# A transformer layer with routed experts on eight cores: how gate rows reach all partitions, how the routing is computed, and when weight chunks are split

## The chip, the cores and the metric

The kernel runs on the 8 cores of one Trainium2 chip, with no exchange between cores. The metric is the device time of the slowest core, in microseconds (us); lower is better. TensorE is called PE below, VectorE DVE, ScalarE ACT, GpSimd POOL, and SyncE SP, as in the profile.

## The reference, cut to what matters

```python
x = x + linear_attention(layernorm(x)) @ Wo.T + bo      # 4 sequences of 1024 tokens, 256 channels
h = layernorm(x)
scores = sigmoid(h @ gate_w.T)                          # 16 experts, 4 groups of 4
sc = scores + bias_e
group_scores = top_k(sc.reshape(T, 4, 4), 2)[0].sum(-1) # sum of the two best of each group
# the two best groups stay, the others' scores become 0; the 4 best experts of what is left
topk_w = scores[topk_idx]
topk_w = topk_w / (topk_w.sum(-1, keepdims=True) + 1e-20) * 2.5
combine = zeros(T, 16).at[topk_idx].add(topk_w)
routed = sum over e of combine[:, e] * (relu(h @ up_w[e].T) ** 2) @ down_w[e].T     # 128 hidden each
shared = (relu(h @ shared_up.T) ** 2) @ shared_down.T                               # 512 hidden
x = x + routed + shared
```

## The kernel before, in words

Each core owns 512 tokens (half a sequence). It reads the other half as well, for the sums over keys. Matmuls that need accuracy run as three products of fp32r parts: an operand is split into a high part (a copy with rounding, by ACT) and a low part (the difference, by DVE or POOL).

The first half of the span is the layernorm, the keys and queries, the attention state, and the projection that gives x1, the residual stream. After it come the second layernorm, the gate logits and the experts. All 16 experts are computed for all tokens, and each token's weight for an expert (0 for most) multiplies the hidden values. The 512 shared hidden units and the 16 experts form CH = 20 equal chunks of 128 hidden units: chunks 0 to 3 are shared (SHARED = 4), chunk j from 4 on is expert j - 4. For a chunk, `up(j)` (L482, matmuls at L466) makes 128 x 512 hidden values in one of four banks of PSUM (HID_BANKS, L37), in 6 matmuls of 512 columns. `down(j)` (L495, matmuls at L510) adds the chunk's contribution to two banks (DOWN_BANKS, 5 and 6), again in 6 matmuls. Between them:

- for shared chunks ACT does relu, square and the high part (`relu` L622, `square` L628), and DVE the low part (`y_low` L946);
- for an expert DVE does two operations (`weigh` L928: L939 multiplies relu(hid) with the gate row, L943 multiplies again with relu(hid)), ACT makes the high part (L639), and DVE the low part.

DVE does the whole routing first (`route_scores`, `route_group`, `route_pick`, L875 to L926), then the four `y_low` of the shared chunks, then `weigh(4)`, `weigh(5)`, `y_low(4)` and so on.

The hidden values lie as hidden unit x token, so `weigh` needs the gate weights of an expert as a row over 512 tokens, the same in all 128 partitions. The routing gives them as token x expert (`r_root`). So PE transposes them (`g_turn` L453, into bank 7, GATE_BANK), ACT copies 16 x 512 out (`g_out` L650) and stores it to `g_dram` by a DMA of its own queue (L655). SP waits for that store (L256) and reads rows back with `partition_broadcast` (`g_load` L252), in five loads (G_LOADS L40: expert 0 alone, 1 to 3, 4 to 7, 8 to 11, 12 to 15), 256 KB for each expert.

The order on each engine is written out by hand, and semaphores alone connect engines:

- PE, L544 to L565: 6 warm matmuls, the first half of the tokens for chunks 0 and 1, a transpose of the second half, chunk 2, both halves of the gate logits (`gate` L431, L440), the second half of chunks 0 to 2 (EARLY = 3), then `up(3)` to `up(6)`, `down(0)`, `g_turn`, `down(1)`, `up(7)`, `down(2)`, `down(3)`, and from there `up(s)` and `down(s - 4)` in turns.
- ACT, L657 to L722: `f_split_hi(j)` (L606, L608) makes the high part of the weights of chunk j. Chunk 0 is split before the exponents of the keys (`k_exponent` L589), chunks 1 to 5 at later places of the attention, and chunk j + AHEAD (6) in the loop, after `square(j)`. So chunks 6 and 7 are split behind `square(0)` and `square(1)`. `g_out` stands behind `square(2)`.
- POOL, L1032 to L1077: `f_split_lo(j)` (L1041, L1043) makes the low part of chunk j when its high part is there. Chunk 0's stands before the softmax work on the queries (L1069), all others behind it.
- SP, L263 to L274: weight loads of two chunks (512 KB) into four slots (`f_load` L243). Load n from 4 on waits until both chunks of load n - 4 have their low parts. Eight loads, then the first three `g_load`, two weight loads, two `g_load`, and the output.

`g_turn` waits until the weights are done and until ACT has read chunk 3 out of bank 7 (L456). `up(8)` is the first that needs a bank read by `weigh`: it waits for `weigh(4)` (L487). `up(7)` waits for `gT_out` (L492). `down(0)` waits until ACT has copied the transposed x1 out of banks 5 and 6 (L498).

The waits around `weigh` and around the loads of gate rows:

```python
for n, (lo, _) in enumerate(G_LOADS):     # L935, in weigh(j), e = j - SHARED
    if e == lo:
        dve.wait_ge(g_spread[n], 16)
...
if n == 0:                                # L255, in g_load(n)
    sp.wait_ge(g_saved, 16)
if lo >= 2 * GB:
    sp.wait_ge(weighed, hi - 2 * GB)
```

Of the kernel before, what the change touches and what calls it, by code (L numbers as in the profile page):

```python
# [36 lines left out]
HID_BANKS, Y_BANKS, DOWN_BANKS = (0, 3, 4, 7), (1, 2), (5, 6)  # L37
GATE_BANK = 7
SLOTS, PER_LOAD = 4, 2
G_LOADS = ((0, 1), (1, 4), (4, 8), (8, 12), (12, 16))  # L40


def layer_kernel(nc, x, weights, rows, columns, identity, masks, out):
# [16 lines left out]
    with ExitStack() as ctx:  # L60
# [45 lines left out]
        k_sum = sb("k_sum", [P, KC, 4])  # L106
        r_score = sb("r_score", [P, OWN, E])
        r_pick = sb("r_pick", [P, OWN, E])
        r_half = sb("r_half", [P, 2, OWN * EG, 2])
        r_pair = sb("r_pair", [P, OWN * EG, 3])  # L110
        r_group = sb("r_group", [P, 2, OWN, EG])
        r_above = sb("r_above", [P, OWN * EG, 2, EG])
        r_list = sb("r_list", [P, OWN, E + 4])
        r_best = sb("r_best", [P, OWN, 8])
        r_left = sb("r_left", [P, OWN, E + 4])
        r_sum = sb("r_sum", [P, 2, OWN])
        r_root = sb("r_root", [P, 1, OWN, E])
        r_exp = sb("r_exp", [P, OWN, 2, E])


# [106 lines left out]
        @block.sync  # L227
        def _(sp):
            own = x[0:TOK, :].rearrange("(p t) c -> p t c", t=OWN)
            other = x[TOK:SEQ, :].rearrange("(p t) c -> p t c", t=OWN)  # L230
            sp.dma_start(x_tok[:, 0:2, :], own[:, 0:2, :]).then_inc(x_in[0], 16)
            sp.dma_start(x_tok[:, 2:4, :], own[:, 2:4, :]).then_inc(x_in[1], 16)
            sp.dma_start(raw_k[:], weights[:, 0:PIECE]).then_inc(k_in, 16)
            sp.dma_start(x_tok[:, 4:6, :], other[:, 0:2, :]).then_inc(x_in[2], 16)
            sp.dma_start(x_tok[:, 6:8, :], other[:, 2:4, :]).then_inc(x_in[3], 16)
            sp.dma_start(raw_q[:], weights[:, PIECE:2 * PIECE]).then_inc(q_in, 16)
            sp.dma_start(col_c[:], columns).then_inc(columns_in, 16)
            sp.dma_start(row_c[:], rows.partition_broadcast(P)).then_inc(rows_in, 16)
# [12 lines left out]

            def g_load(n):  # L252

                lo, hi = G_LOADS[n]
                if n == 0:  # L255
# [4 lines that stand above are left out]
                sp.dma_start(g_slots[(lo // GB) % 2][:, lo % GB:lo % GB + hi - lo, :],  # L260
                             g_dram[lo:hi, :].partition_broadcast(P)).then_inc(g_spread[n], 16)

            for load in range(8):  # L263
                f_load(load)
            for n in range(3):
                g_load(n)
            f_load(8)
            f_load(9)
            g_load(3)
            g_load(4)  # L270
            for c in range(KC):
                sp.wait_ge(summed, c + 1)
                sp.dma_start(out[c * P:(c + 1) * P, :], out_chan[:, c, :]).then_inc(stored, 16)
            sp.wait_ge(stored, 16 * KC)  # L274

        @block.tensor
        def _(pe):
# [175 lines left out]
            def g_turn():  # L453
                pe.wait_ge(weight_done, 1)

                pe.wait_ge(*hid_read(HID_BANKS.index(GATE_BANK)))  # L456
                for t in range(OWN):
                    mm = pe.transpose(bank[0:E, GATE_BANK, t * P:(t + 1) * P], r_root[:, 0, t, :], ident)
                mm.then_inc(gT_full, 1)

            def up_product(j, tokens):
                n = 0
# [19 lines left out]
            def up(j):  # L482
# [5 lines left out]
                if HID_BANKS[j % len(HID_BANKS)] == GATE_BANK:  # L488

                    pe.wait_ge(gate_exp, 1)  # L490
                    if j >= len(HID_BANKS):
                        pe.wait_ge(gT_out, 1)  # L492
                up_product(j, slice(0, TOK)).then_inc(hid_full, 1)

            def down(j):  # L495
                if j == 0:

                    pe.wait_ge(x1T_out, KC)  # L498
                passes = [(w_hi, y_hi), (w_lo, y_hi), (w_hi, y_lo)]
                order = [(n, c) for n in range(3) for c in range(KC)]  # L500
                if j == CH - 1:
# [42 lines left out]
                x1_turn(c)  # L544
            f_turn(0)
            warm(6, GATE_BANK)
            up_by_half(0, range(EARLY - 1))
            f_turn(1)
            up_by_half(0, range(EARLY - 1, EARLY))
            for h in range(2):  # L550
                gate(h)
            up_by_half(1, range(EARLY))

            for j in range(EARLY, 2 * SHARED - 1):
                up(j)
            down(0)
            g_turn()
            down(1)
            up(2 * SHARED - 1)
            for j in range(2, SHARED):  # L560
# [7 lines left out]
        def _(act):  # L568
# [80 lines left out]

            def g_out():  # L650
                act.wait_ge(gT_full, 1)
                a.activation(g_chan, bank[0:E, GATE_BANK, :], ACT.Copy).then_inc(gT_out, 1)

                act.wait_ge(gT_out, 1)
                act.dma_start(g_dram, g_chan).then_inc(g_saved, 16)  # L655

            act.dma_start(ident_c[:], identity).then_inc(ident_in, 16)  # L657
            a.preload_act_table_set("natural_log_exp_and_others")
# [29 lines left out]
                o_w_hi, 1)  # L688
            e_out(1)
            xe_copy(0)  # L690
            f_split_hi(1)
            f_split_hi(2)
            for c in range(KC):
                act.wait_ge(qT_full, c + 1)
                a.activation(q_chan[:, c, :], bank[:, QT_BANK[c], :], ACT.Copy).then_inc(qT_out, 1)
            xe_copy(1)
            f_split_hi(3)
            for c in range(KC):
                act.wait_ge(oT_full, c + 1)
                a.activation(o_hi[:, c, :], bank[:, OT_BANK[c], :], ACT.Copy).then_inc(oT_hi, 1)  # L700
            ln_root("o0")
            f_split_hi(4)
            ln_root("o1")
            f_split_hi(5)
            ln_root("f0")
            f_apply(0)
            f_high(0)
# [6 lines left out]
            for j in range(CH):  # L714
# [1 line left out]
                for ahead in ([0], [1], list(range(2, SHARED)))[j] if j < 3 else []:  # L716
                    relu(ahead)
                square(j)
                if j + AHEAD < CH:
                    f_split_hi(j + AHEAD)  # L720
                if j == 2:
                    g_out()  # L722

        @block.vector
        def _(dve):
# [158 lines left out]
            def route_group():  # L884

                by_group = r_list[:, :, 0:E].rearrange("p t (g e) -> p t g e", e=EG)
                pairs = r_half[:].rearrange("p h (t g) e -> p h t g e", g=EG)

                v.tensor_tensor(pairs[:, 0], by_group[:, :, :, 0::2], by_group[:, :, :, 1::2], ALU.max)
                then(v.tensor_tensor(pairs[:, 1], by_group[:, :, :, 0::2], by_group[:, :, :, 1::2], ALU.min))  # L890
                v.tensor_tensor(r_pair[:, :, 0:2], r_half[:, 0], r_half[:, 1], ALU.add)
                then(v.tensor_tensor(r_pair[:, :, 2], r_half[:, 0, :, 0], r_half[:, 0, :, 1], ALU.add))
                best = r_group[:, 0]
                then(v.tensor_reduce(best.rearrange("p t g -> p (t g)"), r_pair[:], AX.X, ALU.max))

# [14 lines left out]
            def route_pick():  # L910
# [5 lines left out]
                for t in range(OWN):  # L916
                    last = v.match_replace(r_left[:, t, :], r_best[:, t, :], r_list[:, t, :], -NONE)
                then(last)
                then(v.tensor_scalar(r_pick[:], r_left[:, :, 0:E], -NONE, None, ALU.is_equal))
                then(v.tensor_tensor(r_root[:, 0], r_score[:], r_pick[:], ALU.mult))  # L920
                then(v.tensor_reduce(r_sum[:, 0, :], r_root[:, 0], AX.X, ALU.add))
                then(v.tensor_scalar(r_sum[:, 0, :], r_sum[:, 0, :], 1e-20, None, ALU.add))
                then(v.reciprocal(r_sum[:, 1, :], r_sum[:, 0, :]))
                v.scalar_tensor_tensor(out=r_root[:, 0], in0=r_root[:, 0], scalar=ROUTED_SCALE,
                                       in1=r_sum[:, 1, :].unsqueeze(2).broadcast_to([P, OWN, E]),
                                       op0=ALU.mult, op1=ALU.mult).then_inc(weight_done, 1)  # L926

            def weigh(j):  # L928
# [104 lines left out]
        def _(pool):  # L1033
# [33 lines left out]
            for j in range(2):  # L1067
                pool.wait_ge(q_top_done, j + 1)
                g.tensor_tensor(heads(j), heads(j), of_heads(q_top, j), ALU.subtract).then_inc(q_less, 1)  # L1069
            pool.wait_ge(row_done, 1)  # L1070
            g.tensor_tensor(x_const, x_tok[:, 0:OWN, :], o_row[:].unsqueeze(1).broadcast_to([P, OWN, C]),
                            ALU.add).then_inc(const_done, 1)
            pool.wait_ge(q_sum_done, 1)
            for j in range(2):
                g.tensor_tensor(heads(j), heads(j), of_heads(q_sum[:, 1, :], j), ALU.mult).then_inc(q_soft, 1)
            for j in range(1, CH):
                f_split_lo(j)  # L1077


# [53 lines left out]
```

## Time and profile before

| | us |
|---|---|
| median of 3 runs | 123.53 (122.82 to 123.6) |
| the profiled execution's own time | 122.23 |
| its span on the slowest core (core 3) | 120.4 |
| its spans on all cores | 116.1 to 120.4 |
| PE busy | 106.1 (88% of the span) |
| DVE busy | 83.6 (69%) |
| ACT busy | 49.8 (41%) |
| POOL busy | 37.0 (31%) |

The span runs from the first to the last instruction of a core; the execution's own time is 1.8 us longer. Times of events are counted from the start of the span of their core. "Idle" in brackets is the time in which an engine did nothing just before an instruction, with what released it.

### The profile page before, as it was taken

Reading aid. Unit: us, or ns where it says so; the run is one execution under the profiler, and the core shown is the slowest. Engines: PE = TensorE matmul, PEld = TensorE weight load, DVE = VectorE, ACT = ScalarE, POOL = GpSimd, SP = SyncE. Lnnn points to the kernel's source line nnn. Section 1 sums busy time; section 2 is a strip of 40 time slices with the busy share of each in tenths; the row PEclk is TensorE's granted clock in tenths of the full one; section 3 lists DMA queues with packets and bytes.
Section 4 is the critical chain, followed back from the end, with each engine's and each line's share of the span. In section 5 each row is a group of like instructions: output and inputs, shape, how many; then the busy total and the mean of one; then the engine's idle time right before and its main releaser. Section 6 shows DMA issues by size and latency. Waiting matters only on the chain.

```text
span 120.4 us, 1665 instructions; the slowest of 8 cores (116.1 to 120.4 us)
## 1 busy us (share of the span) xinstructions
PE 106.1 (88%) x572; PEld 89.3 (74%) x572; DVE 83.6 (69%) x206; ACT 49.8 (41%) x102; POOL 37.0 (31%) x35
## 2 busy tenths in 40 slices
PE   6998997599997995999999980699999999999990
PEld 6986694589993794899876750578888888888860
DVE  0689999819956799734997311399999766777521
ACT  4156280934535422535983800336474531111100
POOL 0014807117964044000260440236657540000000
PEclk9999999959999999999999999559999999999998
DMA  3999993000014500500004119980946400000004
GB/s 97 186 288 244 344 332 97 0 0 0 0 22 155 169 11 0 174 0 0 0 5 118 67 37 222 280 327 16 337 182 150 199 0 0 0 0 0 0 0 174
DMA packets 4215, 12.74 MB, mean 106 GB/s; under 512 B 608, under 2 KB 864, under 8 KB 3824
## 3 DMA queue, kind: packets, MB, share of 16 engines
q1 hardware_dynamic: 4032, 12.56, 34.0%
q10 hardware_dynamic: 176, 0.10, 0.3%
q8 instruction: 4, 0.07, 0.3%
q14 instruction: 3, 0.02, 0.1%
HBM read 12.09 MB, written 0.56 MB: 105 GB/s over the span
## 4 chain that ended last, share of the span: by engine, by line
PE 53%; DVE 25%; DMA 12%; ACT 4%; issue 2%; SPq 1%; DVEq 0%; ACTq 0%
PE bank L510 19%; PE bank L466 17%; PE bank L370 6%; DMA x_tok<-x 5%; DMA xn<-g_dram 5%; DVE xT_lo L778 2%; DVE root L752 2%; PE bank L362 2%; DVE k_top L783 2%; PE bank L440 2%; DVE x_tok L852 1%; PE bank L352 1%; DMA g_dram<-raw_k 1%; ACT e_chan L592 1%; PE bank L350 1%
## 5 line engine op out<-in xcount | busy, mean ns | idle before, releaser
L1043 POOL TENSOR_TENSOR w_lo<-raw_f,w_hi 128x512 fp32r<-128x512 f32 x20 | 26.1, 1306 | 44.6 <-ACT w_hi L608 44.6
L639 ACT ACTIVATE xT_hi<-bank 128x512 fp32r<-128x512 f32 x20 | 12.0, 600 | 28.4 <-DVE bank L943 28.3
L466 PE MATMUL bank<-f_hi,w_hi 128*128 128x512 f32 (+1 forms) x46 | 13.8, 383 | 4.8 <-DVE bank L943 4.7
L950 DVE TENSOR_TENSOR xT_lo<-bank,xT_hi 128x512 fp32r<-128x512 f32 x20 | 13.6, 682 | 2.8 <-ACT xT_hi L639 2.8
L466 PEld LDWEIGHTS bank<-f_hi,w_hi 128*128 128x128 f32 x46 | 8.3, 197 | 6.9 <-issue 5.8
L466 PE MATMUL bank<-f_lo,w_hi 128*128 128x512 f32 (+1 forms) x46 | 13.3, 372 | 0.0
L466 PE MATMUL bank<-f_hi,w_lo 128*128 128x512 f32 (+1 forms) x46 | 13.3, 372 | 0.0
L510 PE MATMUL bank<-xT_lo,w_hi 128*128 128x512 f32 x40 | 13.0, 404 | 0.1
L510 PE MATMUL bank<-xT_hi,w_hi 128*128 128x512 f32 x40 | 13.0, 403 | 0.0
L510 PE MATMUL bank<-xT_hi,w_lo 128*128 128x512 f32 x40 | 12.9, 401 | 0.0
L608 ACT ACTIVATE w_hi<-raw_f 128x512 fp32r<-128x512 f32 x20 | 12.4, 623 | 0.0
L939 DVE SCALAR_TENSOR_TENSOR e_chan<-bank,xn 128x512 f32<-128x512 f32 x8 | 5.5, 688 | 9.0 <-DMA xn<-g_dram 7.0
L943 DVE SCALAR_TENSOR_TENSOR bank<-bank,e_chan 128x512 f32<-128x512 f32 x16 | 11.2, 700 | 0.5
L281 PE MATMUL bank<-ones_c 128*128 128x128 f32 x66 | 10.6, 333 | 1.1 <-DVE eps_c L954 1.1
L281 PEld LDWEIGHTS bank<-ones_c 128*128 128x128 f32 x66 | 10.2, 247 | 1.1 <-DVE eps_c L954 1.1
L466 PEld LDWEIGHTS bank<-f_hi,w_lo 128*128 128x128 f32 x46 | 8.5, 194 | 1.5
L466 PEld LDWEIGHTS bank<-f_lo,w_hi 128*128 128x128 f32 x46 | 8.5, 195 | 1.5
L510 PEld LDWEIGHTS bank<-xT_lo,w_hi 128*128 128x128 f32 x40 | 7.7, 195 | 2.2 <-DVE xT_lo L950 0.5
L510 PEld LDWEIGHTS bank<-xT_hi,w_lo 128*128 128x128 f32 x40 | 7.8, 195 | 1.7
L510 PEld LDWEIGHTS bank<-xT_hi,w_hi 128*128 128x128 f32 x40 | 7.7, 195 | 1.6
L370 PEld LDWEIGHTS bank<-e_tok,xn 128*128 128x128 f32 x64 | 7.9, 200 | 0.2
L370 PE MATMUL bank<-e_tok,xn 128*128 128x128 f32 x64 | 7.9, 281 | 0.0
(140 smaller groups left out, 163.8 us busy)
## 6 DMA issues: line engine op xcount, KB each, us to landing
raw_f<-weights SPq DMA_DIRECT2D x10, 512.0 KB, 7.0
e_tok<-g_dram SPq DMA_DIRECT2D x2, 1024.0 KB, 8.1
x_tok<-x SPq DMA_DIRECT2D x4, 256.0 KB, 5.0
xn<-g_dram SPq DMA_DIRECT2D x1, 1024.0 KB, 7.5
xn<-g_dram SPq DMA_DIRECT2D x1, 768.0 KB, 8.7
out<-x_tok SPq DMA_DIRECT2D x2, 256.0 KB, 2.1
row_c<-rows SPq DMA_DIRECT2D x1, 392.0 KB, 8.8
raw_k<-weights SPq DMA_DIRECT2D x1, 256.0 KB, 5.6
```

Of the source, the lines that this page charges most:

```text
L281: pe.matmul(bank[:, at, 0:P], ones_c[:], ones_c[:], start=True, stop=True)
L362: mm = pe.transpose(bank[:, E_BANK[c][j], t * P:(t + 1) * P], e_chan[:, c, at:at + P], ident)
L370: mm = pe.matmul(bank[:, XE_BANK[c][k], c * P:(c + 1) * P], xn[:, t, k * P:(k + 1) * P], e_tok[:, t, c * P:(c + 1) * P], start=t == 0, sto ...
L440: mm = pe.matmul(bank[:, GATE_BANK, t * 2 * E:(t + 1) * 2 * E], part[:, k, t * P:(t + 1) * P], gate_parts[:, k].rearrange("p n e -> p (n e)"),
L466: mm = pe.matmul(bank[:, HID_BANKS[j % len(HID_BANKS)], tokens], w[:, at:at + P], a[:, k, tokens], start=n == 0, stop=n == 3 * KC - 1)
L510: mm = pe.matmul(bank[:, DOWN_BANKS[c], :], w[:, col:col + P], part[:, j % HB, :], start=j == 0 and n == 0, stop=j == CH - 1 and n == 2)
L608: a.activation(w_hi[:, f_columns(j)], f_raw(j), ACT.Copy).then_inc(f_w_hi, 1)
L639: a.activation(y_hi[:, j % HB, :], y, ACT.Copy).then_inc(y_hi_done, 1)
L939: v.scalar_tensor_tensor(out=u[:, j % HB, :], in0=hid, scalar=0.0, in1=g_of(e), op0=ALU.max, op1=ALU.mult).then_inc(weighed, 1)
L943: v.scalar_tensor_tensor(out=bank[:, Y_BANKS[j % YR], :], in0=hid, scalar=0.0, in1=u[:, j % HB, :], op0=ALU.max, op1=ALU.mult).then_inc(ro ...
L950: v.tensor_tensor(y_lo[:, j % HB, :], bank[:, Y_BANKS[j % YR], :], y_hi[:, j % HB, :].bitcast(F32), ALU.subtract).then_inc(y_lo_done, 1)
L1043: g.tensor_tensor(w_lo[:, f_columns(j)], f_raw(j), w_hi[:, f_columns(j)].bitcast(F32), ALU.subtract).then_inc(f_w_lo, 1)
```

## The change

- Three more things are on PE. `g_turn` moves from behind `down(0)` to behind `up(4)`, and uses bank 5. `g_rows(e)` for experts 0 and 1 multiplies the column of gate weights, repeated 128 times, with the identity, so that the row over tokens stands in all partitions of a bank (6, then 5); `g_rows(0)` stands behind `g_turn`, `g_rows(1)` behind `up(5)`. ACT copies both out to the places that the DMA filled before (`g_rows_copy`). `down(0)` now waits for both copies.
- The store to `g_dram` moves from ACT's queue to SP's, behind the eighth weight load. Rows of experts 2 to 15 come by four loads instead of five.
- The routing computes the group scores from the six pairwise sums in three operations in place of four, merges the comparison with the product, and adds the 1e-20 as a seventeenth element of the sum.
- Chunks 1 and 2 are split by ACT right behind chunk 0, before the key exponents, and by POOL between and behind the two L1069 operations. All later splits up to chunk 7 move up by two places, and the loop splits none behind `square(0)` and `square(1)`.
- On PE `gate(0)` moves ahead of the up products, and `f_turn(1)` and chunks 1 and 2 change places accordingly.

The diff, cut to its core:

```diff
-G_LOADS = ((0, 1), (1, 4), (4, 8), (8, 12), (12, 16))
+PE_SPREAD = 2
+G_LOADS = ((PE_SPREAD, 4), (4, 8), (8, 12), (12, 16))
+G_BANK, SPREAD_BANK = 5, (6, 5)
...
-            for n in range(3):
+            sp.wait_ge(gT_out, 1)
+            sp.dma_start(g_dram, g_chan).then_inc(g_saved, 16)
+            for n in range(2):
                 g_load(n)
             f_load(8)
             f_load(9)
+            g_load(2)
             g_load(3)
-            g_load(4)
...
-                pe.wait_ge(*hid_read(HID_BANKS.index(GATE_BANK)))
+                pe.wait_ge(x1T_out, KC)
                 for t in range(OWN):
-                    mm = pe.transpose(bank[0:E, GATE_BANK, t * P:(t + 1) * P], r_root[:, 0, t, :], ident)
+                    mm = pe.transpose(bank[0:E, G_BANK, t * P:(t + 1) * P], r_root[:, t, 0:E], ident)
                 mm.then_inc(gT_full, 1)
+            def g_rows(e):
+                if SPREAD_BANK[e] == G_BANK:
+                    pe.wait_ge(gT_out, 1)
+                for t in range(OWN):
+                    mm = pe.matmul(bank[:, SPREAD_BANK[e], t * P:(t + 1) * P],
+                                   r_root[:, t, e:e + 1].broadcast_to([P, P]), ident, start=True, stop=True)
+                mm.then_inc(g_rows_full, 1)
...
-                    if j >= len(HID_BANKS):
-                        pe.wait_ge(gT_out, 1)
...
-                    pe.wait_ge(x1T_out, KC)
+                    pe.wait_ge(g_rows_out, PE_SPREAD)
...
-            up_by_half(0, range(EARLY - 1))
+            gate(0)
+            up_by_half(0, range(1))
             f_turn(1)
-            up_by_half(0, range(EARLY - 1, EARLY))
-            for h in range(2):
-                gate(h)
+            up_by_half(0, range(1, EARLY))
+            gate(1)
             up_by_half(1, range(EARLY))
-            for j in range(EARLY, 2 * SHARED - 1):
-                up(j)
+            up(EARLY)
+            up(EARLY + 1)
+            g_turn()
+            g_rows(0)
+            up(EARLY + 2)
+            g_rows(1)
+            up(EARLY + 3)
             down(0)
-            g_turn()
             down(1)
...
-                a.activation(g_chan, bank[0:E, GATE_BANK, :], ACT.Copy).then_inc(gT_out, 1)
-                act.wait_ge(gT_out, 1)
-                act.dma_start(g_dram, g_chan).then_inc(g_saved, 16)
+                a.activation(g_chan, bank[0:E, G_BANK, :], ACT.Copy).then_inc(gT_out, 1)
+            def g_rows_copy(e):
+                act.wait_ge(g_rows_full, e + 1)
+                a.activation(g_of(e), bank[:, SPREAD_BANK[e], :], ACT.Copy).then_inc(g_rows_out, 1)
...
             f_split_hi(0)
+            f_split_hi(1)
+            f_split_hi(2)
             k_exponent(0)
...
                 square(j)
-                if j + AHEAD < CH:
-                    f_split_hi(j + AHEAD)
                 if j == 2:
                     g_out()
+                    g_rows_copy(0)
+                if j == 3:
+                    g_rows_copy(1)
+                if 2 <= j < CH - AHEAD:
+                    f_split_hi(j + AHEAD)
...
-                v.tensor_tensor(pairs[:, 0], by_group[:, :, :, 0::2], by_group[:, :, :, 1::2], ALU.max)
-                then(v.tensor_tensor(pairs[:, 1], by_group[:, :, :, 0::2], by_group[:, :, :, 1::2], ALU.min))
-                v.tensor_tensor(r_pair[:, :, 0:2], r_half[:, 0], r_half[:, 1], ALU.add)
-                then(v.tensor_tensor(r_pair[:, :, 2], r_half[:, 0, :, 0], r_half[:, 0, :, 1], ALU.add))
+                v.tensor_tensor(pairs[:, :, :, 0:3], scores[:, :, :, 0:3], scores[:, :, :, 1:4], ALU.add)
+                v.tensor_tensor(pairs[:, :, :, 3:5], scores[:, :, :, 0:2], scores[:, :, :, 2:4], ALU.add)
+                then(v.tensor_tensor(pairs[:, :, :, 5:6], scores[:, :, :, 0:1], scores[:, :, :, 3:4], ALU.add))
...
-                then(v.tensor_scalar(r_pick[:], r_left[:, :, 0:E], -NONE, None, ALU.is_equal))
-                then(v.tensor_tensor(r_root[:, 0], r_score[:], r_pick[:], ALU.mult))
-                then(v.tensor_reduce(r_sum[:, 0, :], r_root[:, 0], AX.X, ALU.add))
-                then(v.tensor_scalar(r_sum[:, 0, :], r_sum[:, 0, :], 1e-20, None, ALU.add))
+                picked = r_root[:, :, 0:E]
+                then(v.scalar_tensor_tensor(out=picked, in0=r_left[:, :, 0:E], scalar=-NONE, in1=r_score[:],
+                                            op0=ALU.is_equal, op1=ALU.mult))
+                then(v.tensor_reduce(r_sum[:, 0, :], r_root[:], AX.X, ALU.add))
...
+                if e < PE_SPREAD:
+                    dve.wait_ge(g_rows_out, e + 1)
...
+            v.memset(r_root[:, :, E:E + 1], 1e-20)
...
                 g.tensor_tensor(heads(j), heads(j), of_heads(q_top, j), ALU.subtract).then_inc(q_less, 1)
+                if j == 0:
+                    pool.wait_ge(k_shift, KC)
+                f_split_lo(j + 1)
...
-            for j in range(1, CH):
+            for j in range(3, CH):
                 f_split_lo(j)
```

## Rows read from the trace of the kernel before

**Rows 1.** Cores: span and mean granted TensorE clock.

```profile
core 1: 116.1 us, clock 0.985
core 3: 120.4 us, clock 0.953
```

**Rows 2.** Core 3, chain that ended last, in order: start us, us, what.

```profile
29.61 3.57 PE bank L370 x32
...
64.33 0.61 DVE xT_lo L950
...
67.27 1.62 DMA g_dram<-raw_k
...
68.91 5.81 DMA xn<-g_dram
...
81.86 1.36 PE bank L466 x6
```

**Rows 3.** Core 3, timeline of PE: start us, us, instruction, [idle before].

```profile
22.45 1.09 PE L362 MATMUL bank<-ident_c,e_chan 128*128 128x128 f32 x8 [2.27 <-ACT e_chan L592]
...
48.27 1.09 PE L450 MATMUL bank<-ident_c,x_tok 128*128 128x128 f32 x8 [1.44 <-DVE x_tok L852]
...
61.03 0.61 PE L466 MATMUL bank<-f_hi,w_hi 128*128 128x512 f32 x2
...
63.79 0.61 PE L510 MATMUL bank<-xT_hi,w_hi 128*128 128x512 f32 x2
...
65.55 0.60 PE L458 MATMUL bank<-ident_c,r_root 128*16 128x128 f32 x4
...
76.42 1.19 PE L466 MATMUL bank<-f_hi,w_hi 128*128 128x512 f32 x2 [4.68 <-DVE bank L943]
...
81.67 0.65 PE L466 MATMUL bank<-f_hi,w_hi 128*128 128x512 f32 x2
```

**Rows 4.** Core 3, timeline of DVE in the routing.

```profile
57.89 0.19 DVE L889 TENSOR_TENSOR r_half<-r_list 128x32 f32<-128x32 f32 x1
...
58.54 0.20 DVE L894 TENSOR_REDUCE r_group<-r_pair 128x16 f32<-128x48 f32 x1
...
59.43 0.29 DVE L905 TENSOR_REDUCE r_group<-r_above 128x16 f32<-128x128 f32 x1
59.75 1.14 DVE L907 SCALAR_TENSOR_TENSOR r_list<-r_group,r_list 128x64 f32<-128x64 f32 x1
...
62.23 0.91 DVE L919 TENSOR_SCALAR r_pick<-r_left 128x64 f32<-128x64 f32 x1
...
63.69 0.17 DVE L922 TENSOR_SCALAR r_sum<-r_sum 128x4 f32<-128x4 f32 x1
...
64.10 0.22 DVE L924 SCALAR_TENSOR_TENSOR r_root<-r_root,r_sum 128x64 f32<-128x64 f32 x1
```

**Rows 5.** Core 3, timeline of POOL.

```profile
23.50 1.06 POOL L1069 TENSOR_TENSOR q_tok<-q_tok,q_top 128x512 f32<-128x512 f32 x1 [2.99 <-DVE q_top L799]
...
59.51 1.29 POOL L1043 TENSOR_TENSOR w_lo<-raw_f,w_hi 128x512 fp32r<-128x512 f32 x1 [12.69 <-ACT w_hi L608]
61.79 1.29 POOL L1043 TENSOR_TENSOR w_lo<-raw_f,w_hi 128x512 fp32r<-128x512 f32 x1 [0.98 <-ACT w_hi L608]
```

**Rows 6.** Core 3, timeline of ACT: the copy for g_out.

```profile
66.67 0.57 ACT L652 ACTIVATE raw_k<-bank 16x512 f32<-16x512 f32 x1
```

**Rows 7.** Core 5, timeline of ACT: the first key exponent.

```profile
20.54 0.69 ACT L592 ACTIVATE e_chan<-bank,k_top 128x512 f32<-128x512 f32 x1 [2.82 <-DVE k_top L789]
```

**Rows 8.** Core 5, weight load of chunks 2 and 3, issued at 7.0.

```profile
DMA to landing us min/median/max: 11.8/11.8/11.8
```

**Rows 9.** Page, DMA issues: the load of the rows of experts 1 to 3.

```profile
xn<-g_dram SPq DMA_DIRECT2D x1, 768.0 KB, 8.7
```

**Rows 10.** Core 3, windows: length, busy us (instructions) of five engines, PEclk, DMA share, GB/s.

```profile
24.00:27.00 3.00, 3.00 (x10) 2.47 (x9) 0.54 (x2) 1.29 (x2) 0.56 (x1) 0.50 0.00 0
...
48.00:52.00 4.00, 3.62 (x28) 3.16 (x29) 3.29 (x16) 1.59 (x4) 0.00 (x0) 1.00 0.43 131
```

More of the change, by code:

```diff
@@ L108, in layer_kernel @@
         r_pick = sb("r_pick", [P, OWN, E])
-        r_half = sb("r_half", [P, 2, OWN * EG, 2])
-        r_pair = sb("r_pair", [P, OWN * EG, 3])
+        r_pair = sb("r_pair", [P, OWN * EG, 6])
         r_group = sb("r_group", [P, 2, OWN, EG])
@@ L116, in layer_kernel @@
         r_sum = sb("r_sum", [P, 2, OWN])
-        r_root = sb("r_root", [P, 1, OWN, E])
+        r_root = sb("r_root", [P, OWN, E + 1])
         r_exp = sb("r_exp", [P, OWN, 2, E])
@@ L187, in layer_kernel @@
         gT_full, gT_out, g_saved = sem("gT_full"), sem("gT_out"), sem("g_saved")
+        g_rows_full, g_rows_out = sem("g_rows_full"), sem("g_rows_out")
         g_spread = [sem(f"g_spread{k}") for k in range(len(G_LOADS))]
@@ L690, in _ @@
             xe_copy(0)
-            f_split_hi(1)
-            f_split_hi(2)
+            f_split_hi(3)
+            f_split_hi(4)
             for c in range(KC):
@@ L696, in _ @@
             xe_copy(1)
-            f_split_hi(3)
+            f_split_hi(5)
             for c in range(KC):
@@ L701, in _ @@
             ln_root("o0")
-            f_split_hi(4)
+            f_split_hi(6)
             ln_root("o1")
-            f_split_hi(5)
+            f_split_hi(7)
             ln_root("f0")
@@ L886, in route_group @@
                 by_group = r_list[:, :, 0:E].rearrange("p t (g e) -> p t g e", e=EG)
-                pairs = r_half[:].rearrange("p h (t g) e -> p h t g e", g=EG)
-                v.tensor_tensor(pairs[:, 0], by_group[:, :, :, 0::2], by_group[:, :, :, 1::2], ALU.max)
-                then(v.tensor_tensor(pairs[:, 1], by_group[:, :, :, 0::2], by_group[:, :, :, 1::2], ALU.min))
-                v.tensor_tensor(r_pair[:, :, 0:2], r_half[:, 0], r_half[:, 1], ALU.add)
-                then(v.tensor_tensor(r_pair[:, :, 2], r_half[:, 0, :, 0], r_half[:, 0, :, 1], ALU.add))
+                scores = r_list[:, :, 0:E].rearrange("p t (g e) -> p t g e", e=EG)
+                pairs = r_pair[:].rearrange("p (t g) n -> p t g n", g=EG)
+                v.tensor_tensor(pairs[:, :, :, 0:3], scores[:, :, :, 0:3], scores[:, :, :, 1:4], ALU.add)
+                v.tensor_tensor(pairs[:, :, :, 3:5], scores[:, :, :, 0:2], scores[:, :, :, 2:4], ALU.add)
+                then(v.tensor_tensor(pairs[:, :, :, 5:6], scores[:, :, :, 0:1], scores[:, :, :, 3:4], ALU.add))
                 best = r_group[:, 0]
@@ L918, in route_pick @@
                 then(last)
-                then(v.tensor_scalar(r_pick[:], r_left[:, :, 0:E], -NONE, None, ALU.is_equal))
-                then(v.tensor_tensor(r_root[:, 0], r_score[:], r_pick[:], ALU.mult))
-                then(v.tensor_reduce(r_sum[:, 0, :], r_root[:, 0], AX.X, ALU.add))
-                then(v.tensor_scalar(r_sum[:, 0, :], r_sum[:, 0, :], 1e-20, None, ALU.add))
+                picked = r_root[:, :, 0:E]
+                then(v.scalar_tensor_tensor(out=picked, in0=r_left[:, :, 0:E], scalar=-NONE, in1=r_score[:],
+                                            op0=ALU.is_equal, op1=ALU.mult))
+                then(v.tensor_reduce(r_sum[:, 0, :], r_root[:], AX.X, ALU.add))
                 then(v.reciprocal(r_sum[:, 1, :], r_sum[:, 0, :]))
-                v.scalar_tensor_tensor(out=r_root[:, 0], in0=r_root[:, 0], scalar=ROUTED_SCALE,
+                v.scalar_tensor_tensor(out=picked, in0=picked, scalar=ROUTED_SCALE,
                                        in1=r_sum[:, 1, :].unsqueeze(2).broadcast_to([P, OWN, E]),
```

## The prediction, made before the changed kernel was run

> **What bounds the kernel now.** I read four views, in this order. The cores first: spans differ by 4.3 us, and the longest one has the lower mean clock [rows 1], so both a wait and TensorE's clock have to be in the story. I take core 3, the slowest. Then the chain that ended last, in order of time. From 48 us it goes through PE, then DVE's routing, then ACT, then two DMAs: the store of the gate weights, 1.62 us, and the first load of a gate row, 5.81 us [rows 2]. Behind them it is PE alone, 6 matmuls of `up` or `down` every 1.36 us [rows 2]. Third, PE's timeline shows what this costs: PE has done `down(3)`, waits 4.68 us for `weigh(4)`, and starts `up(8)` at 76.42 [rows 3]. `up(8)` and `down(4)` then take until 81.67, 5.25 us, where two blocks of six elsewhere take 2.76 (`up(5)` and `up(6)`, 61.03 to 63.79) [rows 3]. That is half clock, 1.2 GHz for 2.4, behind the pause. So the gate rows cost 4.68 + 2.5 = 7.2 us of PE on this core. Fourth, DVE's and POOL's timelines: inside the routing two operations of 64 elements take 1.14 and 0.91 us, where their like take 0.2 [rows 4], and each ends within 0.1 us of a POOL split that began before it (59.51 + 1.29, 61.79 + 1.29) [rows 5].
>
> **The routing.** It ends at 64.33, where the first `y_low` starts [rows 2]. The edits:
>
> - The pairs: L889 to L894 takes 58.54 - 57.89 = 0.65 with two steps that wait [rows 4]. Three operations back to back with one wait: I take 0.43 (each added one some 0.11, the last its full 0.2). The reduce then has 96 elements for 48; between 0.20 (48) and 0.29 (128) [rows 4] that is 0.25. Net -0.17.
> - L919 and L920 (62.23 to 63.43) become one operation like L924, 0.22 and 0.02 to the next: -0.95. L922 goes: 0.17 and the step, -0.20 [rows 4].
> - L907 stays, but no split stands beside it. No row shows it without one. The ends are 0.22 (L924, the same kind and size) and 1.14 as now. I take 0.22, since its end coincides with POOL's on core 3, and the tensor_scalar at L919 shows the same pattern: -0.92. If it is slow by itself, the sum below is 0.9 smaller.
>
> The Trainium skill (SBUF — State Buffer, Who interferes with whom) says that a VectorE operation with two SBUF inputs is fully blocked while a GpSimd operation that reads SBUF is running, if that one began first. By it L907 costs what L924 costs, and the whole 0.92 goes; without the rule the sum could keep it. The rows above agree with the rule in both operations, without proving it.
>
> Sum: -0.17 - 0.95 - 0.20 - 0.92 = -2.24, so the weights are done at W = 62.1. The extra element of the sum and the memset at the start (DVE waits for x then) cost nothing I can name; at most 0.1.
>
> **Splitting ahead.** This is what removes POOL from the routing. ACT now splits chunks 1 and 2 before the key exponents: 2 x 0.52 us into an idle time of 2.82 (core 5) [rows 7]. The splits need the load of chunks 2 and 3, which lands latest on core 5: issued 7.0, 11.8 us to landing, 18.8 [rows 8]. The second split then ends at about 19.4, and the exponent starts at 20.54 [rows 7]: 1.1 us of cover. If the load is later than that, every microsecond is lost one for one. On POOL the first extra split starts when the second key shift is done and should end about when the second L1069 can start (23.50, after 2.99 us of idle) [rows 5]; it delays that by 0 to 1.3 us. Behind it is ACT's exponent of the queries, whose sum DVE takes only after it has centred Wo, for which it waits for PE. That is the cover; if it were gone, the delay would reach `q_turn`. Cost 0, at most 1.3. All later splits keep their places, with chunk numbers two higher, so the contention they have now stays. Weight loads 4 to 7 leave earlier: load 7 waited for the split that ends at 63.08 (61.79 + 1.29) [rows 5]; now it has landed when the gate rows move, and SP can take up the store at once.
>
> **PE, around the routing.** The gate matmuls change their order, not their number: `gate(1)` still waits for the low part of the second half, so logits come at the same time, give or take 0.15. `up(3)`, `up(4)` end at 61.03 [rows 3]. Then:
>
> - PE waits for W until 62.2: a pause of 1.15 us that was not there.
> - Instructions on 128 columns of fp32 take 3.57 us in a row of 32, 0.11 each [rows 2]. `g_turn` has 4 (0.60 busy with its end) [rows 3], so 0.45: 62.65. `g_rows(0)`: 4 fp32 matmuls, each recorded as 2 such instructions, so 8 take 0.9: 63.55. No row shows them with one column repeated as the weights; at half clock they would be 1.8, and less than the 0.45 of the transposes I don't expect. Then `up(5)` 1.38: 64.9, `g_rows(1)` 0.9: 65.8, `up(6)` 1.38: 67.2.
> - ACT: from the first `y_low` to `g_out` it is 66.67 - 64.33 = 2.34 now [rows 2, 6], with one split of 0.52 in it that is gone: 1.82, so `g_out` starts at 63.9 and gT_out is at 64.5. `g_rows(1)` needs it at 64.9, no wait. Then `g_rows_copy(0)`, the split of chunk 8, `square(3)`, its high part, `g_rows_copy(1)`, with 0.5 to 0.65 each: rows of expert 1 are out at 67.25.
> - `down(0)` waits for that: 67.35, another pause of 0.15. It started at 63.79 before [rows 3]. Behind it stand all downs, and the price of the wait is these 0.15. If ACT were 1 us later, it would be 1.15.
> - `down(0)`, `down(1)`, `up(7)`, `down(2)`, `down(3)`: 5 x 1.37 = 6.85: `up(8)` can start at 74.2.
>
> **The wait that goes, and what is late next.** `weigh(4)` starts behind `y_low(3)` at 67.5 and ends at 68.9; `weigh(5)` at 70.3. `up(8)` at 74.2 finds its bank read for 5 us. Next is `weigh(6)`, the first with a row by DMA: gT_out 64.5, store 1.62 [rows 2]: 66.2; the load has 512 KB. Ends: 5.8 (256 KB, the first) [rows 2] and 8.7 (768 KB, the second) [rows 9]; I take 6.8: 73.0. It is needed by `up(10)` at 74.2 + 2 x 2.74 = 79.7, less 1.4 for `weigh(6)`: 78.3. Cover 5.3 us at 6.8, 3.4 at 8.7. The next load, four rows, is wanted 5.5 us later and was never late. The DMA issue leaves ACT (about 0.4, in its idle time) for SP, where the weight load behind it isn't due for many chunks.
>
> **Sum.** `up(8)` starts at 74.2 for 76.42: -2.2. It runs at full clock: 5.25 - 2.74 = -2.5. From `up(9)` on the pace is PE's, 1.36 for six matmuls [rows 2], with the same work: 0. Together -4.7: span 115.7, own time of the profiled execution 122.23 - 4.7 = 117.5. The median of before is 1.3 above that execution, and nothing in the profile says that this goes: 123.53 - 4.7 = **118.8**. If these 1.3 were late landings in the wait that is now hidden, it would be 117.5.
>
> **The rivals.**
>
> - One low-clock stretch. The pause of 1.15 us sends TensorE to 1.2 GHz. Against: 1.44 us of idle at 46.8 left the clock at 1.00 from 48 to 52 [rows 3, 10]. For: a pause of 2.27 us before 22.45 was followed by 0.50 from 24 to 27 [rows 3, 10], and the second pause comes soon. Price up to 2.5, as in the stretch behind 76.42: -2.2, 121.3.
> - Two low stretches, the case on the other side. Both pauses, at 61 and 67, lower the clock, each for some 6.8 us (an estimate: the 5.25 behind 76.42 [rows 3] and 1.5 at the end of the pause, where the clock had already fallen), and PE, which has no spare time, loses half of each: 2 x 3.4 - 4.7 = +2.1, 125.6. It decides once more than 9.4 us run at 1.2 GHz. Against it is the same row of 1.44 us. The Trainium skill (TensorE: Matmul & The Clock Gate, A second HAM failure mode) tells of a kernel whose frequent short idles between groups of matmuls made the clock fall again and again; here there are two short ones, not many, and the trace of before doesn't show it for short ones.
> - The DMA takes the place of the wait. Rows of experts 2 and 3 land more than 12 us behind their issue, with the other cores loading at once. At 16 us PE pauses 4 us at `up(10)` and has its slow stretch again: about 0, 123.5. Against: 5.8 and 8.7 measured with more bytes in flight [rows 2, 9].
> - The change doesn't do what it says in the routing: L907 and the merged operation stay slow by themselves. Then W is 63.95, all behind it 1.85 later: -2.85, 120.7.
>
> **How the numbers follow.** Forecast 118.8, between 117.0 (the median's 1.3 gone, the routing 0.5 shorter than taken) and 120.0 (L907 slow, ACT a little late): 0.74. Routing slow: 0.07. One low stretch: 0.10. DMA: 0.05. Two low stretches: 0.04. The range 117.0 to 121.5 holds the first three. A measurement of this kernel tells about 1% from no change. Faster by over 1%: 0.74 + 0.07 + 0.10 + 0.01 of the DMA case = 0.92; within 1%: 0.04; slower: 0.04.
>
> **What would show it.** Right: L907 and the merged L919 near 0.22, POOL idle from 47 to 65; PE's idle before `g_turn` about 1.1 and before `down(0)` under 0.5; no idle before `up(8)`, PEclk 1.00 from 28 us to the end; `g_rows` 0.9 each; `weigh(6)` waits for its DMA till about 73 without PE noticing. Wrong: a clock of 0.50 behind 61 us, PE idle at `down(0)` of over 1 us (ACT's chain), PE idle before `up(10)`, or the first key exponent later than now behind the split of chunk 2.

## The result, and the profile after

The changed kernel takes 119.04 us (median of 4 runs, 117.79 to 119.52), the kernel before 123.34 in the same comparison; the ratio is 0.9648, with a 95% interval of 0.9594 to 0.9703. The forecast was 118.8. The profiled execution took 118.57 us, on a span of 116.8. In some executions the cores of one die run slower at a lower clock: the medians below count them, the ratios leave them out.

The cores first, as in [rows 1]. Core 3 is again among the slowest, but its clock is 0.981 for 0.953, and the cores at 0.997 or more end two microseconds earlier.

```profile
core 0: 114.4 us, clock 0.999
core 3: 116.8 us, clock 0.981
```

PE's timeline on core 3, which answers to [rows 3]:

```profile
49.29 1.09 PE L454 MATMUL bank<-ident_c,x_tok 128*128 128x128 f32 x8 [1.45 <-DVE x_tok L873]
...
61.83 0.61 PE L479 MATMUL bank<-f_lo,w_hi 128*128 128x512 f32 x2
63.42 0.60 PE L462 MATMUL bank<-ident_c,r_root 128*16 128x128 f32 x4 [0.98 <-DVE r_root L946]
63.86 1.06 PE L470 MATMUL bank<-ident_c,r_root 128*128 128x128 f32 x8
64.67 0.70 PE L479 MATMUL bank<-f_hi,w_hi 128*128 128x512 f32 x2
...
66.14 1.05 PE L470 MATMUL bank<-ident_c,r_root 128*128 128x128 f32 x8
...
68.42 0.72 PE L521 MATMUL bank<-xT_hi,w_hi 128*128 128x512 f32 x2
...
75.33 0.62 PE L479 MATMUL bank<-f_hi,w_hi 128*128 128x512 f32 x2
```

Since the start of the first instruction differs by core and execution, I measure from the x1 transposes (L450 before, L454 now). `up(8)` starts 75.33 - 49.29 = 26.04 us behind them, for 76.42 - 48.27 = 28.15 before [rows 3]. In the profile after it is 26.03 to 26.06 on all eight cores. Before it was 26.2 to 28.3, as the first gate row landed 3.9 to 6.0 us behind its issue. The pause before `g_turn` is 0.98, there is none before `up(8)`, and the chain that ended last has no DMA behind the load of x any more. It goes through PE alone, at 1.36 for six matmuls, without a slow piece:

```profile
67.19 1.39 PE bank L479 x6
68.58 2.83 PE bank L521 x12
71.41 1.36 PE bank L479 x6
72.77 2.72 PE bank L521 x12
75.49 1.36 PE bank L479 x6
76.85 1.36 PE bank L521 x6
```

DVE's timeline on core 3, for [rows 4]: L928 is the old L907, and L941 the merged operation. At 73.87 `weigh(6)` starts, which has waited for its DMA while PE worked on.

```profile
59.14 0.21 DVE L911 TENSOR_TENSOR r_pair<-r_list 128x48 f32<-128x48 f32 x1
...
59.58 0.26 DVE L915 TENSOR_REDUCE r_group<-r_pair 128x16 f32<-128x96 f32 x1
...
60.85 0.22 DVE L928 SCALAR_TENSOR_TENSOR r_list<-r_group,r_list 128x64 f32<-128x64 f32 x1
...
62.41 0.22 DVE L941 SCALAR_TENSOR_TENSOR r_root<-r_left,r_score 128x64 f32<-128x64 f32 x1
...
73.87 0.69 DVE L963 SCALAR_TENSOR_TENSOR e_chan<-bank,xn 128x512 f32<-128x512 f32 x1 [2.03 <-DMA xn<-g_dram]
```

POOL's timeline, for [rows 5]: one early split fits to 0.05 us ahead of the second L1069 operation (now L1094), and nothing runs for 19 us around the routing.

```profile
23.21 1.27 POOL L1068 TENSOR_TENSOR w_lo<-raw_f,w_hi 128x512 fp32r<-128x512 f32 x1 [1.67 <-DVE k_top L810]
24.53 1.06 POOL L1094 TENSOR_TENSOR q_tok<-q_tok,q_top 128x512 f32<-128x512 f32 x1
...
66.83 1.29 POOL L1068 TENSOR_TENSOR w_lo<-raw_f,w_hi 128x512 fp32r<-128x512 f32 x1 [18.99 <-ACT w_hi L623]
```

ACT's timeline: the three early splits, the first key exponent with 1.79 us of idle time still in front of it (2.8 before), and the copy of the second row, which ends as `down(0)` starts.

```profile
18.53 1.66 ACT L623 ACTIVATE w_hi<-raw_f 128x512 fp32r<-128x512 f32 x3
21.98 0.69 ACT L607 ACTIVATE e_chan<-bank,k_top 128x512 f32<-128x512 f32 x1 [1.79 <-DVE k_top L810]
...
67.76 0.59 ACT L671 ACTIVATE xn<-bank 128x512 f32<-128x512 f32 x1
```

### The profile page after: what moved, and what is told of

It reads as the page before. It is cut to its first block, busy times and chain, and to the rows that moved or that the text cites. A ratio compares the mean times of both kernels' runs of the same rounds, so it can differ in the third digit from the quotient of the medians.

```text
span 116.8 us, 1697 instructions; the slowest of 8 cores (113.8 to 116.8 us)
## 1 busy us (share of the span) xinstructions
PE 105.5 (90%) x588; PEld 89.7 (77%) x588; DVE 82.1 (70%) x204; ACT 50.5 (43%) x104; POOL 36.8 (32%) x35
## 4 chain that ended last, share of the span: by engine, by line
PE 62%; DVE 26%; DMA 4%; ACT 3%; issue 2%; SPq 0%
PE bank L521 23%; PE bank L479 19%; PE bank L374 6%; DMA x_tok<-x 4%; PE bank L366 2%; DVE xT_lo L799 2%; DVE root L773 2%; DVE xn L785 2%; DVE stats L792 2%; PE bank L444 2%; DVE k_top L804 2%; PE bank L470 2%; DVE x_tok L873 2%; PE bank L354 1%; ACT e_chan L607 1%
## 5 line engine op out<-in xcount | busy, mean ns | idle before, releaser
L479 PE MATMUL bank<-f_hi,w_hi 128*128 128x512 f32 (+1 forms) x46 | 13.3, 370 | 0.0
L521 PE MATMUL bank<-xT_lo,w_hi 128*128 128x512 f32 x40 | 12.5, 389 | 0.0
L963 DVE SCALAR_TENSOR_TENSOR e_chan<-bank,e_tok 128x512 f32<-128x512 f32 x8 | 5.5, 689 | 4.2 <-PE bank L479 3.4
```

What stands on the lines that cost most here:

```text
L479: mm = pe.matmul(bank[:, HID_BANKS[j % len(HID_BANKS)], tokens], w[:, at:at + P], a[:, k, tokens], start=n == 0, stop=n == 3 * KC - 1)
L521: mm = pe.matmul(bank[:, DOWN_BANKS[c], :], w[:, col:col + P], part[:, j % HB, :], start=j == 0 and n == 0, stop=j == CH - 1 and n == 2)
L963: v.scalar_tensor_tensor(out=u[:, j % HB, :], in0=hid, scalar=0.0, in1=g_of(e), op0=ALU.max, op1=ALU.mult).then_inc(weighed, 1)
```

## The experiments

All ratios are to the kernel before, with their 95% intervals. "To up(8)" is the time from the x1 transposes to `up(8)` on PE: 28.15 before (core 3), 26.04 after.

**The splits back at their old places.** `f_split_hi(1)` and `(2)` go back behind `xe_copy(0)`, the later ones two places back, and on POOL:

```diff
-                if 2 <= j < CH - AHEAD:
+                if j < CH - AHEAD:
                     f_split_hi(j + AHEAD)
...
-                if j == 0:
-                    pool.wait_ge(k_shift, KC)
-                f_split_lo(j + 1)
...
-            for j in range(3, CH):
+            for j in range(1, CH):
                 f_split_lo(j)
```

> The changed kernel with all weight splits back where they were (chunks 6 and 7 behind square(0) and square(1)). Theory 1, POOL's splits block two-input operations of DVE: L928 and L941 take about 1.1 and 0.7 to 0.9 again for 0.22, the routing takes 7.1 us for 5.5, PE idles 2.6 before g_turn, and the time is 1.6 to 1.9 above the changed kernel's: about 120.8. Theory 2, as theory 1 but TensorE's clock falls behind the longer pause: 2.5 more, 123.3. Theory 3, the split places don't matter: 119.0.

Measured: 122.63 us, ratio 0.9897 (0.981 to 0.9983), 2.5% of the time before above the changed kernel. The timelines of POOL, DVE and PE on core 4, the slowest:

```profile
60.11 1.29 POOL L1066 TENSOR_TENSOR w_lo<-raw_f,w_hi 128x512 fp32r<-128x512 f32 x1 [12.91 <-ACT w_hi L623]
62.38 1.26 POOL L1066 TENSOR_TENSOR w_lo<-raw_f,w_hi 128x512 fp32r<-128x512 f32 x1 [0.97 <-ACT w_hi L623]
```

```profile
60.21 1.28 DVE L926 SCALAR_TENSOR_TENSOR r_list<-r_group,r_list 128x64 f32<-128x64 f32 x1
...
62.82 0.90 DVE L939 SCALAR_TENSOR_TENSOR r_root<-r_left,r_score 128x64 f32<-128x64 f32 x1
```

```profile
64.51 0.60 PE L462 MATMUL bank<-ident_c,r_root 128*16 128x128 f32 x4 [2.71 <-DVE r_root L944]
```

The same two operations take 1.28 and 0.90 for 0.22 each, and both end some 0.1 us behind the POOL split that began before them. So it is the splits at these places that make them slow, which the trace before had only suggested. The edit moves ACT's splits too; that POOL's are the ones that block rests on the ends, which agree in both operations here and in [rows 4, 5]. PE's pause becomes 2.71 us, and it has a price of its own. Windows of core 4, then of core 6 (length, busy us and instructions of five engines, PEclk, DMA share, GB/s):

```profile
66.00:68.00 2.00, 2.00 (x8) 1.71 (x8) 0.69 (x1) 2.00 (x5) 0.00 (x0) 0.50 0.35 129
```

```profile
66.00:68.00 2.00, 2.00 (x15) 1.78 (x14) 0.65 (x1) 1.97 (x5) 0.54 (x1) 1.00 0.12 33
```

Core 6 alone of the eight kept its clock behind this pause, and takes 27.77 to up(8); the seven others take 29.1 to 29.3. So 27.77 - 26.04 = 1.73 us is the longer routing, and the other 1.3 to 1.5 is one low-clock stretch. That is theory 2, with about 1.4 for the 2.5 that it expected.

**The old routing operations, the splits still early.** `route_group` and `route_pick` as before, with `r_root` in its new shape.

> The changed kernel with the old routing operations. Theory 1, most of the routing's gain is the absent POOL split: the old tensor_scalar takes about 0.2, the routing 6.1 us for 5.5, the time 0.65 above the changed kernel: 119.7. Theory 2, the tensor_scalar is slow by itself (0.9 as before): the routing 6.8, 120.3.

Measured: 119.73 us, ratio 0.9697 (0.9637 to 0.9756); to up(8) 26.62, 0.58 more than the changed kernel. DVE's timeline on core 6:

```profile
62.34 0.20 DVE L941 TENSOR_SCALAR r_pick<-r_left 128x64 f32<-128x64 f32 x1
62.57 0.23 DVE L942 TENSOR_TENSOR r_root<-r_score,r_pick 128x64 f32<-128x64 f32 x1
```

The tensor_scalar that took 0.91 [rows 4] takes 0.20. That is theory 1: fewer operations are worth 0.6 us of the routing, the absent splits the other 1.7. The interval doesn't tell this kernel from the changed one; the trace does.

**Only the splits ahead**, in the kernel before.

> The kernel before with only the weight splits moved ahead. Theory 1, the routing loses 1.7 us and ACT's way to the store loses another 0.5, all of it on the path through the first gate row: up(8) 2.4 earlier, time 2.4 below before, about 121; the eighth weight load no longer stands beside the store. Theory 2, the DMA sets the end of the wait by other loads, and the gain is under 1: 122.5 or more.

Measured: 122.63 us, ratio 0.9912 (0.986 to 0.9964), which is about 1.1 us for the 2.4 expected. On core 5 `up(8)` comes 27.21 behind the x1 transposes, 1.1 less than the 28.28 of the same core before. ACT's timeline on core 5 has part of the rest:

```profile
65.23 0.62 ACT L608 ACTIVATE w_hi<-raw_f 128x512 fp32r<-128x512 f32 x1
66.47 0.59 ACT L652 ACTIVATE raw_k<-bank 16x512 f32<-16x512 f32 x1 [0.61 <-PE bank L458]
```

The gate weights are ready 1.6 us earlier, but `g_turn` still stands behind `down(0)` on PE, and ACT waits 0.61 us for it. The split that I had thought gone (0.5) is the one behind `square(2)`, which this kernel still has. So neither theory holds: the load does follow the store, but 0.6 and 0.5 of the gain never reach the store. On this trace the shorter routing needs the new place of `g_turn` to count in full; the new place was not tried without the rest.

**All gate rows by DMA**, everything else as in the changed kernel.

```diff
-PE_SPREAD = 2
-G_LOADS = ((PE_SPREAD, 4), (4, 8), (8, 12), (12, 16))
+PE_SPREAD = 0
+G_LOADS = ((0, 1), (1, 4), (4, 8), (8, 12), (12, 16))
...
-                    pe.wait_ge(g_rows_out, PE_SPREAD)
+                    pe.wait_ge(gT_out, 1)
...
-            g_rows(0)
...
-            g_rows(1)
...
-                    g_rows_copy(0)
-                if j == 3:
-                    g_rows_copy(1)
```

> The changed kernel without its gate rows by TensorE: rows of all experts by five DMA loads as in the kernel before, but with the early store, the short routing and the early splits. Theory 1, the early store alone has nearly caught up: weights at 63.3, store issued 65.8, landed 67.4, first row 5.8 later at 73.2, up(8) at 74.7, a pause of 1.4 us on PE and no low clock, 0.6 below the changed kernel: 118.4. Theory 2, the TensorE rows are what takes the DMA off the path: landing varies by core (4 to 6.3 us), pauses over 2 us come on some core and the clock falls behind them: 2 us or more above the changed kernel, 121.

Measured: 119.53 us, ratio 0.9672 (0.961 to 0.9734), not told apart from the changed kernel. To up(8) it takes 24.1 on the cores where the first row lands early, and up to 25.8 on the others, always less than 26.04. PE's timeline of core 5, the slowest:

```profile
62.90 0.60 PE L462 MATMUL bank<-ident_c,r_root 128*16 128x128 f32 x4 [0.98 <-DVE r_root L941]
...
74.10 0.70 PE L479 MATMUL bank<-f_hi,w_hi 128*128 128x512 f32 x2 [1.03 <-DVE bank L962]
...
77.56 0.73 PE L521 MATMUL bank<-xT_lo,w_hi 128*128 128x512 f32 x2 [0.91 <-DVE xT_lo L969]
```

The row of expert 0 comes 1.03 late, the rows of the next load make `down(4)` 0.91 late. Here 25.35 + 0.91 = 26.3 stand against 26.04: the slowest core is as slow as with the rows by TensorE. The clock didn't fall behind pauses of 1.0 to 1.5 us. So the 1.6 us that PE spends on two rows buy independence from the DMA, and no time on the core that counts. Neither theory got it: theory 1 was right on the pauses and 1.1 us too low on the time.

**The pause before up(8) filled, in the kernel before.** The matmuls write bank 2, which `weigh(5)` writes too, so its L943 (L950 in this run) waits for them.

```diff
+            pe.wait_ge(y_lo_done, SHARED)
+            for _ in range(18):
+                mm = pe.matmul(bank[:, Y_BANKS[1], 0:P], ones_c[:], ones_c[:], start=True, stop=True)
+            mm.then_inc(filled, 1)
             for s in range(2 * SHARED, CH + LAG):
```

> The kernel before with 18 matmuls of ones (4.0 us, into a bank that is free then) in PE's pause before up(8), their result unused. Theory 1, the low clock behind the pause comes from the pause and costs 2.5 us: no stretch at 0.50 behind 72 us, up(8) and down(4) take 2.7 us for 5.25, time 2 to 2.5 below before: 121.0. Theory 2, the clock falls whatever PE does there, or the pause alone is the cost: 123.3.

Measured: 121.93 us, ratio 0.9897 (0.9826 to 0.9968). PE's timeline of core 3:

```profile
72.61 4.18 PE L565 MATMUL bank<-ones_c 128*128 128x128 f32 x36
77.52 0.70 PE L467 MATMUL bank<-f_hi,w_hi 128*128 128x512 f32 x2 [0.72 <-DVE bank L950]
...
80.42 0.73 PE L511 MATMUL bank<-xT_lo,w_hi 128*128 128x512 f32 x2 [0.39 <-DVE xT_lo L957]
80.98 0.62 PE L467 MATMUL bank<-f_hi,w_hi 128*128 128x512 f32 x2
```

The clock stays at full speed on all cores from 72 us to their end, so it is the pause that lowers it. `up(8)` and `down(4)` take 80.98 - 77.52 = 3.46 us for 5.25 [rows 3], 1.8 less and not 2.5, since at full clock PE meets the next wait: the low part of expert 0, which DVE makes behind `weigh(5)`, is late because the second load is. The slow clock had hidden it. The ratio stands for 1.3 us, below the 2 to 2.5 of theory 1, which is right on the clock and too high on its price.

**More work ahead of the two short pauses**, in the changed kernel.

```diff
             up(EARLY + 1)
+            up(EARLY + 2)
             g_turn()
             g_rows(0)
-            up(EARLY + 2)
-            g_rows(1)
             up(EARLY + 3)
+            g_rows(1)
+            up(2 * SHARED - 1)
             down(0)
             down(1)
-            up(2 * SHARED - 1)
```

> The changed kernel with up(5) ahead of g_turn and up(7) ahead of down(0), so that PE has work while DVE routes and ACT copies the rows out. Theory 1, the two short pauses (0.98 before g_turn, 0.1 to 0.2 before down(0)) are all that PE loses here: from the start of the x1 transposes to up(8) it takes 24.9 us for 26.0, time 117.9, 1.1 below the changed kernel. Theory 2, ACT's chain to the second row's copy moves back with g_turn and down(0) waits for it all the same: 119.0.

Measured: 117.88 us, ratio 0.9536 (0.9483 to 0.9588). PE's timeline of core 4:

```profile
49.57 1.09 PE L454 MATMUL bank<-ident_c,x_tok 128*128 128x128 f32 x8 [1.43 <-DVE x_tok L873]
...
63.92 0.60 PE L462 MATMUL bank<-ident_c,r_root 128*16 128x128 f32 x4
...
74.38 0.62 PE L479 MATMUL bank<-f_hi,w_hi 128*128 128x512 f32 x2
```

No pause is left behind the gate matmuls, and to up(8) it is 24.81, 1.23 less. That is theory 1.

**The early pause filled**, in the changed kernel, where PE waits for the key exponents.

```diff
             key(1)
+            warm(9, PREP_BANK)
             e_turn(0)
```

> The changed kernel with 9 matmuls of ones (2.0 us) in the pause of 2.27 us before the e_turn transposes. Theory 1, that pause is why some cores run 3.4 us at half clock from about 23 us, and these are the slowest cores: no such stretch on any core, the slowest span 1.3 to 1.7 lower, 117.5. Theory 2, the clock there doesn't hang on that pause, or the matmuls delay the transposes: 119.0 or more.

Measured: 117.5 us, ratio 0.9506 (0.9458 to 0.9554), 1.5 us below the changed kernel by the medians and 1.8 by the ratios. PE's timeline of core 6:

```profile
20.24 2.17 PE L285 MATMUL bank<-ones_c 128*128 128x128 f32 x18
22.67 1.09 PE L366 MATMUL bank<-ident_c,e_chan 128*128 128x128 f32 x8 [0.25 <-ACT e_chan L608]
```

What it took away can be seen in the changed kernel, whose cores 0 and 3 differ from 24 to 26 us (windows of core 0, then of core 3):

```profile
24.00:26.00 2.00, 2.00 (x14) 1.82 (x13) 0.96 (x3) 1.60 (x3) 2.00 (x2) 1.00 0.48 117
```

```profile
24.00:26.00 2.00, 2.00 (x9) 1.84 (x8) 1.04 (x2) 1.63 (x6) 1.95 (x3) 0.50 0.19 25
```

From the first key exponent to the x1 transposes core 3 takes 49.29 - 21.98 = 27.3 us, core 0 takes 46.91 - 21.26 = 25.65. So one low stretch costs 1.7 there. Four of the five slowest cores of the changed kernel have it. The fifth, core 4, has one from 10 to 14 us instead. In all kernels without the filling, 35 of 64 core profiles have a clock below 1.00 between 22 and 28 us, and the slowest core is always among them; with the filling, none of 32. That is theory 1.

**Both**, and then fewer rows by TensorE.

> The changed kernel with both, up(5) and up(7) ahead and the early pause filled. Theory 1, the two gains are at different places and add: 116.4. Theory 2, another core or the DMA of the rows for experts 2 and 3 becomes the bound: 117.5.

Measured: 116.18 us, ratio 0.9411 (0.9366 to 0.9455): the gains add, theory 1. With `PE_SPREAD = 1`, the load of rows 1 to 3 in 768 KB:

> As e8_ups_and_filled, but with one gate row by TensorE (expert 0) and rows 1 to 3 by the first load of 768 KB. Theory 1, the second row costs PE 0.8 us and the DMA has the cover: from the x1 transposes to up(8) 24.0 us, weigh(5) waits till the load lands some 7 us behind its issue, before up(9) needs it, time 115.4, 0.8 below e8. Theory 2, the load of 768 KB lands 8 us or more behind its issue on some core, PE pauses before up(9), time 116.2 or more.

Measured: 116.38 us, ratio 0.9456 (0.9409 to 0.9504). PE's timeline of core 3 has the wait of theory 2, at the last third of `down(4)`, not at `up(9)`: the low part of expert 0 stands on DVE behind `weigh(5)`, and that waits for the load:

```profile
74.88 0.73 PE L521 MATMUL bank<-xT_lo,w_hi 128*128 128x512 f32 x2 [0.78 <-DVE xT_lo L972]
```

> As e9, with the row of expert 1 in a load of its own (256 KB). Theory 1, the small load lands 1 to 2 us before the one of 768 KB would, so no core pauses before up(9): 115.3. Theory 2, the time to the first bytes (3 us) decides, not the size, and e9 and e10 are within 0.3%.

Measured: 115.58 us, ratio 0.9378 (0.9335 to 0.9422). No core pauses behind the gate matmuls, as theory 1 has it. Since the interval overlaps those of the two kernels before it, this one is not shown to be the best of the three. All three are clearly below the changed kernel.

In these last kernels another low stretch shows, and the slowest core is one that has it. Core 5 of the last one, its span and a window:

```profile
core 5: 113.8 us, clock 0.982
11.00:13.00 2.00, 2.00 (x5) 1.56 (x6) 1.93 (x9) 1.29 (x4) 0.12 (x2) 0.50 0.94 176
```

PE has waited 1.78 us there for the first tile of x, behind the warm matmuls of the start. The other cores end at 112.1 to 112.9. With the early pause filled alone it is core 7 (115.9 us), with both changes core 0 (115.5), and with one row by TensorE cores 3 and 0 (114.2 and 114.1). No run takes this stretch away, so its price is not known apart from that of the late tile.

## Why the prediction was right

- **The bound and the size.** A wait and a low clock behind it were named, and both are gone. `up(8)` was forecast 74.2 - 48.27 = 25.9 us behind the x1 transposes and is at 26.04. The low stretch that cost 2.5 is gone, and the pace behind it is 1.36 as taken.
- **The routing.** Forecast -2.24, measured from its first operation to the first `y_low`: 7.7 before, 63.28 - 57.80 = 5.48 after, -2.2. That L907 would take 0.22 was a choice between two ends; the first two experiments bear it out, with 1.7 us for the splits in both operations together and 0.6 for the fewer operations. The rule that the prediction leaned on speaks of two inputs in SBUF. L907 has two, and L919, a tensor_scalar, has one, so L919's agreement with it was less than the prediction took it for; that it shrinks without the splits was measured (0.20).
- **PE around it.** The pause before `g_turn` is 0.98 for 1.15, a row takes 0.81 for 0.9, `down(0)` starts within 0.1 of `up(6)`'s end for 0.15. The logits come 0.22 later relative to the x1 transposes (57.80 - 49.29 for 56.56 - 48.27), for the 0.15 that I allowed. I put it down to `gate(0)`, which now stands ahead of `f_turn(1)`; that was not tested.
- **Splitting ahead at no cost.** Right: 1.79 us of cover is left before the exponent, and the L1069 operation starts as soon as it could.
- **The cover over the DMA.** The row landed for 73.87, forecast 73.0, both well before 78.3. The load behind it came late too, `weigh(8)` waited 0.79 us for it at 78.59, and PE did not notice.
- **The span** was forecast 115.7 and is 116.8. Core 3 reaches the x1 transposes 1.02 us later than in the profile before; DVE got its second pair of x tiles 1.1 us later at the start. The 1.3 us between the profiled execution of before and its median, which I kept without a reason, may well be the same thing, an early landing in the profiled one; that wasn't tested. The change doesn't touch it. So part of the closeness of 118.8 to 119.04 is luck: with those 1.3 us dropped, the same sum says 117.5.
- **What it had wrong.** The prediction took the rows by TensorE for what removes the wait. With all rows by DMA the time is the same: the shorter routing, `g_turn` ahead of `down(0)` and the earlier store, together, would have done. The store's new place in the queue was not tried by itself. And the rival of two low stretches was priced at 3.4 each; one behind a pause of 2.71 us costs about 1.4. The other rivals didn't come: the clock held behind 0.98 us of pause, and no load landed late enough.

## What to carry to other kernels

Measure from a mark inside the kernel, not from the start: to `up(8)` the eight cores agree within 0.03 us, while their spans differ by 3. Before a small operation is thought slow, look at what GpSimd does at that moment: two operations of 64 elements hid 1.7 us. And where PE must wait a microsecond or two for others, give it work: useful work moved ahead was worth 1.2 us of the changed kernel's 119, unused matmuls 1.5.

## What the hardware showed that I had not expected

The pause of 2.27 us before the e_turn transposes lowers the clock behind it in about half of the core profiles (35 of 64), the one of 2.71 us before `g_turn` on seven of eight cores, and those of 1.45 us before the x1 transposes and of 0.98 us before `g_turn` on none. The pauses before `up(8)`, 2.2 to 4.8 us in the kernel before and in the one with only the splits ahead, are followed by it on all 16. The length alone doesn't decide. At the start, where PE waits for x behind the warm matmuls, pauses of 0.98 to 2.17 us have a low stretch from 10 to 14 us behind them in 7 of 96 profiles, and others of 1.39 and 1.44 us have none. With eight cores the slowest one nearly always has some such stretch.

The row load moves nothing for its first 1.5 us: it was issued at 67.42 on core 3 of the changed kernel, and the windows from there show the DMA engines idle till 69:

```profile
68.00:69.00 1.00, 1.00 (x6) 0.65 (x5) 1.00 (x2) 0.87 (x2) 0.17 (x2) 1.00 0.00 0
69.00:70.00 1.00, 1.00 (x6) 0.84 (x5) 0.97 (x3) 0.00 (x0) 1.00 (x1) 1.00 0.51 115
```

Why it does, and why the same load of 256 KB lands after 3.7 us on core 2 and 6.1 on core 7 of the kernel with only the splits ahead, stays open.
